# A transformer tower on 8 cores: the high parts of w2 rounded by ScalarE from the loaded w2 instead of by casting DMAs, with new orders on all engines

**Profile.** How to read it: one execution, slowest core, us unless ns; L and a number is a source line. 1 busy time by engine, 2 the same in 40 slices (tenths; PEclk the granted TensorE clock), 3 DMA queues, 4 the chain that set the end, 5 groups by cost and what they waited for, 6 DMA issues and landing times.

```text
span 110.7 us, 2119 instructions; the slowest of 8 cores (109.6 to 110.7 us)
## 1 busy us (share of the span) xinstructions
PE 101.2 (91%) x666; PEld 65.6 (59%) x666; DVE 79.6 (72%) x186; ACT 68.0 (61%) x212; POOL 50.6 (46%) x50
## 2 busy tenths in 40 slices
PE   4973999999999998999999999999999999998980
PEld 3753885737553344545545564666888879555850
DVE  2051324969699999899989999746989799978010
ACT  0321222887999989999999975372482499518100
POOL 2430130000500390594966985999508809990000
PEclk9999999999999999999999999999999999999999
DMA  2381679999999999999999999999999310000202
GB/s 15 62 177 32 166 175 294 273 281 372 330 210 271 296 306 325 309 301 298 293 304 304 310 233 194 289 321 314 352 300 287 122 44 11 0 0 0 95 0 95
DMA packets 15542, 23.13 MB, mean 209 GB/s; under 512 B 1472, under 2 KB 7616, under 8 KB 15532
## 3 DMA queue, kind: packets, MB, share of 16 engines
q1 hardware_dynamic: 10060, 14.25, 46.3%
q0 software_dynamic: 4704, 8.73, 29.1%
q10 hardware_dynamic: 768, 0.03, 0.4%
HBM read 22.48 MB, written 0.52 MB: 208 GB/s over the span
## 4 chain that ended last, share of the span: by engine, by line
PE 61%; POOL 9%; DVE 9%; DMA 8%; ACT 5%; issue 5%; POOLq 1%; ACTq 0%; DVEq 0%
PE scores L700 12%; PE bank L676 10%; PE bank L708 6%; DMA vecs<-emb,idx 5%; PE scores L740 3%; ACT probs L354 3%; PE bank L772 3%; POOL gated L315 3%; DMA idx<-ids 2%; DVE gated L530 2%; PE scores L756 2%; PE scores L757 2%; PE bank L773 2%; POOL w_hi_a L305 2%; PE bank L756 2%
## 5 line engine op out<-in xcount | busy, mean ns | idle before, releaser
L354 ACT ACTIVATE probs<-scores,neg_max 128x256 f32<-128x256 f32 x64 | 29.7, 490 | 2.6 <-DVE neg_max L458 2.2
L458 DVE TENSOR_REDUCE neg_max<-scores 128x4 f32<-128x1024 f32 x16 | 19.4, 1220 | 2.8 <-PE scores L700 2.5
L290 POOL TENSOR_TENSOR w_lo<-w,w_hi 128x512 fp32r<-128x512 f32 (+1 forms) x14 | 18.0, 1303 | 2.2 <-DVE probs L471 2.2
L700 PE MATMUL scores<-k_split,q_all 32*128 32x512 f32 x64 | 16.6, 637 | 0.8 <-ACT probs L354 0.6
L297 POOL DMA_DIRECT2D w_hi<-w_t x6 | 4.6, 776 | 21.2 <-DVE probs L471 21.2
L354 ACT ACTIVATION_READ_ACCUMULATOR probs<-scores,neg_max 128x1 f32 x64 | 14.2, 222 | 0.0
L471 DVE SCALAR_TENSOR_TENSOR probs<-probs,ratio 128x256 f32<-128x256 f32 x32 | 13.7, 479 | 0.1
L756 PE MATMUL bank<-w_lo,q_t 128*128 128x512 f32 (+1 forms) x32 | 12.7, 398 | 0.1
L757 PE MATMUL bank<-w_hi,q_t 128*128 128x512 f32 (+1 forms) x32 | 12.1, 379 | 0.0
L708 PEld LDWEIGHTS bank<-ident,probs 128*128 128x128 f32 x64 | 7.0, 143 | 8.4 <-issue 4.1
L676 PE MATMUL bank<-weights,emb_ct 128*76 128x128 f32 (+1 forms) x64 | 11.8, 328 | 0.0
(11 more groups left out here) (157 smaller groups left out, 186.9 us busy)
## 6 DMA issues: line engine op xcount, KB each, us to landing
w_hi<-w_t POOLq DMA_DIRECT2D x4, 1024.0 KB, 18.0
w<-w_t SPq DMA_DIRECT2D x4, 1024.0 KB, 24.6
weights<-w_t SPq DMA_DIRECT2D x3, 768.0 KB, 29.4
w<-w_t SPq DMA_DIRECT2D x2, 768.0 KB, 34.5
w_hi<-w_t POOLq DMA_DIRECT2D x2, 768.0 KB, 22.5
w_hi_a<-w_t POOLq DMA_DIRECT2D x2, 768.0 KB, 23.4
weights<-wv_t SPq DMA_DIRECT2D x2, 512.0 KB, 13.4
wo<-wo_t SPq DMA_DIRECT2D x1, 1024.0 KB, 16.3
```

The lines of the kernel that those rows point to most:

```text
L290: pool.tensor_tensor(low, raw, high.bitcast(F32), ALU.subtract).then_inc(lo_ok, 1)
L354: activation(probs[:, n % SLOTS, a, :], b[0][:, a * T:(a + 1) * T], ACT.Exp, bias=neg_max[:, n, a:a + 1], accum_out=sums[:, n, a:a + 1]).t ...
L458: vec.tensor_reduce(neg_max[:, 2 * n:2 * n + 2, :].rearrange("p u a -> p (u a)"), scores[n % 2][:, :].rearrange("p (a t) -> p a t", a=4), ...
L700: last = matmul(b[s][:, :], q_all[rows, c, i * P:(i + 1) * P], k_split[rows, c, :, :].rearrange("p a t -> p (a t)"), start=True, stop=True)
```

**Starting point.**

| | us |
|---|---|
| time, median of 3 runs | 115.8 (114.93 to 117.07) |
| profiled execution, its own time | 113.73 |
| its span, slowest core | 110.7 (cores 109.6 to 110.7) |
| TensorE busy in the span | 101.2 (91%) |
| VectorE busy | 79.6 (72%) |
| ScalarE busy | 68.0 (61%) |
| GpSimd busy | 50.6 (46%) |
| DMA traffic | 23.13 MB, mean 209 GB/s |

**Reference program.**

```python
h = emb[x] @ W + b                      # times sqrt(512)
h = h + attention(layernorm(h))         # 16 heads, two softmaxes each, per-head rms norm, then Wo
x1, x3 = split(quant(layernorm(h)) @ w13.T)          # 2 x 1408 columns
inner = rmsnorm(square(relu(x1)) * x3) * norm_w
h = h + quant(inner) @ w2.T             # w2: (512, 1408); out (8, 256, 512), f32
# quant(x): round(x * s) clipped to -128..127, divided by s, with s = 127 / max|x| of the row
```

**Patch.** Four casting DMAs of GpSimd (pieces of 3, 3, 2 and 3 blocks of w2) go. In their place ScalarE makes eleven copies of 128x512, one for each block, from the loaded w2 to the fp32r tile; the subtractions wait for the copy of their block. The lists of all four engines and the bank assignments are new. Besides other exchanges: VectorE's part of the w13 subtractions falls from 10 to 6 and GpSimd's rises from 14 to 18; of the w2 subtractions VectorE has 6 where it had 8; of the six multiplications with norm_b (G3) VectorE has 3 where it had 1; one of the evictions of transposed probabilities, DT 15, goes from ScalarE to VectorE.

```diff
-AV_BANKS = [7, 5, 5, 0, 7]
+AV_BANKS = [7, 5, 1, 5, 2]
@@ PE_ORDER, its end
-... ('U3', (1, 2, 1)), ('DN', (0, 0)), ('IT', (0, 1)), ('DN', (0, 1)), ('DN', (0, 2)), ('IT', (0, 2)), ('DN', (0, 3)), ('DN', (0, 4)), ('IT', (1, 0)), ('IT', (1, 1)), ('IT', (1, 2)), ('DN', (1, 0)), ('DN', (1, 1)), ...]
+... ('U3', (1, 2, 1)), ('IT', (0, 0)), ('IT', (0, 1)), ('DN', (0, 0)), ('DN', (0, 1)), ('DN', (0, 2)), ('IT', (0, 2)), ('DN', (0, 3)), ('IT', (1, 0)), ('DN', (0, 4)), ('IT', (1, 1)), ('DN', (1, 0)), ('IT', (1, 2)), ('DN', (1, 1)), ...]
@@ ACT_ORDER, from the end of attention
-... ('RB', 4), ('HE', 1), ('G1', (0, 0)), ('G3', (0, 0)), ('G1', (0, 1)), ('G1', (0, 2)), ('QT', 1), ('G3', (0, 1)), ...]
+... ('RB', 4), ('G1', (0, 0)), ('HI2', 0), ('HI2', 1), ('G1', (0, 1)), ('HI2', 2), ('HI2', 3), ('G3', (0, 0)), ('HI2', 4), ('QT', 1), ('HI2', 5), ('G1', (0, 2)), ('G3', (0, 1)), ('G3', (0, 2)), ('HI2', 6), ('G1', (1, 0)), ('HI2', 7), ('G3', (1, 0)), ('G1', (1, 1)), ('HI2', 8), ('IM', (0, 0)), ('IM', (0, 1)), ('G1', (1, 2)), ('G3', (1, 1)), ('IT', (0, 0)), ('G3', (1, 2)), ('IM', (0, 2)), ('IT', (0, 1)), ('HI2', 9), ('HI2', 10), ('IM', (1, 1)), ...]
@@ DVE_ORDER: in attention no LO now (before: LO (0, 2) after RT 5, LO (1, 1) after MAX 13); its end
-... ('IA', 1), ('LO2', 9), ('IB', 1), ('I2', (1, 0)), ('I2', (1, 1)), ('I2', (1, 2)), ('Y', 0), ('Y', 1)]
+... ('IA', 1), ('IB', 1), ('I2', (1, 0)), ('LO2', 9), ('LO2', 10), ('I2', (1, 1)), ('I2', (1, 2)), ('Y', 0), ('Y', 1)]
@@ POOL_ORDER, its end
-... ('G3', (1, 0)), ('LO2', 7), ('G3', (1, 1)), ('G3', (1, 2)), ('LO2', 10), ('I1', 1)]
+... ('LO2', 2), ('LO2', 6), ('I1', 0), ('LO2', 8), ('G3', (1, 2)), ('I1', 1)]
@@ GpSimd
                 elif kind == "LO2":
                     m = [n < e for _, e in W2_PIECES].index(True)
                     pool.wait_ge(w2_in[m], 16)
-                    pool.wait_ge(hi2_in[m], 16)
+                    pool.wait_ge(hi2_ok, n + 1)
                     pool.tensor_tensor(w2_lo[:, n, :], w2[:, n, :], w2_hi(n, n + 1)[:, 0, :].bitcast(F32), ALU.subtract).then_inc(lo2_ok, 1)
-                elif kind == "HI2":
-                    k0, k1 = W2_PIECES[n]
-                    if n == 0:
-                        pool.wait_ge(scored, PAIRS)
-                    if k0 == KA:
-                        pool.wait_ge(av_done, TT * NCH)
-                        pool.wait_ge(ssq_done, len(NORMS))
-                    pool.dma_start(w2_hi(k0, k1), w2_t.rearrange("(k p) d -> p k d", p=P)[:, k0:k1, :]).then_inc(hi2_in[n], 16)
@@ ScalarE
+                elif kind == "HI2":
+                    act.wait_ge(w2_in[[n < e for _, e in W2_PIECES].index(True)], 16)
+                    act.wait_ge(scored, PAIRS)
+                    if n >= KA:
+                        act.wait_ge(av_done, TT * NCH)
+                        act.wait_ge(ssq_done, len(NORMS))
+                    activation(w2_hi(n, n + 1)[:, 0, :], w2[:, n, :], ACT.Copy).then_inc(hi2_ok, 1)
@@ VectorE, LO2
-                    dve.wait_ge(hi2_in[m], 16)
+                    dve.wait_ge(hi2_ok, n + 1)
```

More of the change, by code:

```diff
@@ L58 @@
 FLOOR = 1e-5 * float(np.sqrt(EPS))
-PE_ORDER = [('WU', 0), ('ET', 0), ('VT', 0), ('GR', 0), ('GW', (1, 0)), ('YV', 0), ('EM', 0), ('GW', (0, 0)), ('RV', 0), ('GW', (1, 1)), ('QK', 0), ('GW', (0, 1)), ('S', 0), ('S', 1), ('GW', (1, 2)), ('QK', 1), ('GW', (0, 2)), ('S', 2), ('S', 3), ('DT', 0), ('QK', 2), ('GW', (2, 0)), ('QK', 3), ('S', 4), ('DT', 1), ('S', 5), ('GW', (2, 1)), ('S', 6), ('DT', 2), ('V', 0), ('S', 7), ('DT', 3), ('V', 1), ('S', 8), ('DT', 4), ('AV', 0), ('S', 9), ('AV', 1), ('DT', 5), ('S', 10), ('SQ', 0), ('DT', 6), ('AV', 2), ('S', 11), ('DT', 7), ('RB', 0), ('S', 12), ('DT', 8), ('AV', 3), ('S', 13), ('DT', 9), ('SQ', 1), ('WO', (0, 0)), ('WO', (0, 1)), ('DT', 10), ('S', 14), ('RB', 1), ('DT', 11), ('S', 15), ('AV', 4), ('AV', 5), ('WO', (0, 2)), ('SQ', 2), ('DT', 12), ('WO', (0, 3)), ('DT', 13), ('RB', 2), ('DT', 14), ('AV', 6), ('EM', 1), ('DT', 15), ('WO', (1, 0)), ('SQ', 3), ('AV', 7), ('WO', (1, 1)), ('QT', 0), ('RB', 3), ('SQ', 4), ('U1', (0, 0, 0)), ('U1', (0, 0, 1)), ('RB', 4), ('WO', (1, 2)), ('U3', (0, 0, 0)), ('U3', (0, 0, 1)), ('WO', (1, 3)), ('U1', (0, 1, 0)), ('U1', (0, 1, 1)), ('U3', (0, 1, 0)), ('U1', (0, 2, 0)), ('U1', (0, 2, 1)), ('U3', (0, 1, 1)), ('QT', 1), ('U3', (0, 2, 0)), ('U3', (0, 2, 1)), ('U1', (1, 0, 0)), ('U3', (1, 0, 0)), ('U1', (1, 0, 1)), ('U3', (1, 0, 1)), ('U1', (1, 1, 0)), ('U1', (1, 1, 1)), ('U3', (1, 1, 0)), ('U3', (1, 1, 1)), ('U1', (1, 2, 0)), ('IT', (0, 0)), ('U1', (1, 2, 1)), ('U3', (1, 2, 0)), ('U3', (1, 2, 1)), ('DN', (0, 0)), ('IT', (0, 1)), ('DN', (0, 1)), ('DN', (0, 2)), ('IT', (0, 2)), ('DN', (0, 3)), ('DN', (0, 4)), ('IT', (1, 0)), ('IT', (1, 1)), ('IT', (1, 2)), ('DN', (1, 0)), ('DN', (1, 1)), ('DN', (1, 2)), ('DN', (1, 3)), ('DN', (1, 4))]
@@ L62 @@
-ACT_ORDER = [('ET', 0), ('VT', 0), ('GR', 0), ('LM', 1), ('GE', (1, 0)), ('GE', (0, 0)), ('HE', 0), ('QE', 0), ('GE', (1, 1)), ('GE', (0, 1)), ('EXP', 0), ('EXP', 1), ('EXP', 2), ('QE', 1), ('EXP', 3), ('GE', (1, 2)), ('GE', (0, 2)), ('DT', 0), ('EXP', 4), ('QE', 2), ('EXP', 5), ('EXP', 6), ('EXP', 7), ('QE', 3), ('GE', (2, 0)), ('DT', 1), ('EXP', 8), ('EXP', 9), ('EXP', 10), ('GE', (2, 1)), ('EXP', 11), ('DT', 2), ('EXP', 12), ('EXP', 13), ('DT', 3), ('EXP', 14), ('EXP', 15), ('DT', 4), ('EXP', 16), ('EXP', 17), ('DT', 5), ('US', 0), ('EXP', 18), ('EXP', 19), ('DT', 6), ('EXP', 20), ('EXP', 21), ('DT', 7), ('EXP', 22), ('EXP', 23), ('RB', 0), ('DT', 8), ('US', 1), ('EXP', 24), ('EXP', 25), ('DT', 9), ('EXP', 26), ('DT', 10), ('EXP', 27), ('RB', 1), ('DT', 11), ('EXP', 28), ('EXP', 29), ('US', 2), ('EXP', 30), ('DT', 12), ('EXP', 31), ('DT', 13), ('RB', 2), ('DT', 14), ('US', 3), ('L1', 0), ('DT', 15), ('L3', 0), ('US', 4), ('QT', 0), ('RB', 3), ('RB', 4), ('HE', 1), ('G1', (0, 0)), ('G3', (0, 0)), ('G1', (0, 1)), ('G1', (0, 2)), ('QT', 1), ('G3', (0, 1)), ('G3', (0, 2)), ('G1', (1, 0)), ('IM', (0, 0)), ('G1', (1, 1)), ('G3', (1, 0)), ('IM', (0, 1)), ('IT', (0, 0)), ('G3', (1, 1)), ('G1', (1, 2)), ('IM', (0, 2)), ('G3', (1, 2)), ('IT', (0, 1)), ('IT', (0, 2)), ('IM', (1, 1)), ('IM', (1, 2)), ('IT', (1, 0)), ('IT', (1, 1)), ('IT', (1, 2))]
@@ L63 @@
-DVE_ORDER = [('EC', 0), ('LM', 0), ('LM', 1), ('LN', 0), ('VS', 0), ('QE', 0), ('MAX', 0), ('MAX', 1), ('QE', 1), ('RT', 0), ('MIX', 0), ('RT', 1), ('MAX', 2), ('MAX', 3), ('QE', 2), ('MIX', 1), ('QE', 3), ('MAX', 4), ('RT', 2), ('MAX', 5), ('MIX', 2), ('MIX', 3), ('MAX', 6), ('RT', 3), ('M0', 0), ('MIX', 4), ('MAX', 7), ('VE', 0), ('VE', 1), ('MAX', 8), ('RT', 4), ('MIX', 5), ('MAX', 9), ('MIX', 6), ('MIX', 7), ('MS', 0), ('MAX', 10), ('M0', 1), ('RT', 5), ('LO', (0, 2)), ('MAX', 11), ('MIX', 8), ('MIX', 9), ('MAX', 12), ('RT', 6), ('AT', 0), ('MIX', 10), ('MS', 1), ('MAX', 13), ('LO', (1, 1)), ('M0', 2), ('MIX', 11), ('MAX', 14), ('RT', 7), ('AT', 1), ('MIX', 12), ('MAX', 15), ('MIX', 13), ('MS', 2), ('RT', 8), ('MIX', 14), ('L1', 0), ('RT', 9), ('MIX', 15), ('AT', 2), ('L2', 0), ('LO', (2, 3)), ('M0', 3), ('MS', 3), ('L3', 0), ('LO', (3, 0)), ('M0', 4), ('LO', (3, 1)), ('MS', 4), ('LI', 0), ('LO', (3, 2)), ('AT', 3), ('LO', (4, 0)), ('LO', (4, 1)), ('AT', 4), ('LO', (4, 3)), ('G2', (0, 0)), ('L1', 1), ('L2', 1), ('L3', 1), ('LO', (5, 0)), ('G2', (0, 1)), ('G3', (0, 0)), ('LI', 1), ('I0', 0), ('G2', (0, 2)), ('GA', (0, 0)), ('LO2', 1), ('GA', (0, 1)), ('I1', 0), ('GA', (0, 2)), ('IA', 0), ('LO2', 2), ('IB', 0), ('G2', (1, 0)), ('LO2', 3), ('I2', (0, 0)), ('LO2', 4), ('LO2', 5), ('G2', (1, 1)), ('LO2', 6), ('GA', (1, 0)), ('I2', (0, 1)), ('G2', (1, 2)), ('I0', 1), ('I2', (0, 2)), ('LO2', 8), ('GA', (1, 1)), ('I1', 1), ('GA', (1, 2)), ('IA', 1), ('LO2', 9), ('IB', 1), ('I2', (1, 0)), ('I2', (1, 1)), ('I2', (1, 2)), ('Y', 0), ('Y', 1)]
@@ L64 @@
-POOL_ORDER = [('LN', 0), ('HI', 0), ('GO', 3), ('HI', 1), ('HI', 2), ('GO', 10), ('HI', 3), ('LO', (0, 0)), ('LO', (0, 1)), ('HI', 4), ('MS', 0), ('LO', (0, 3)), ('HI', 5), ('GO', 20), ('LO', (1, 0)), ('GO', 21), ('LO', (1, 2)), ('MS', 1), ('LO', (1, 3)), ('HI2', 0), ('HI2', 1), ('HI2', 2), ('MS', 2), ('LO', (2, 0)), ('L1', 0), ('GO', 31), ('LO', (2, 1)), ('MS', 3), ('LO', (2, 2)), ('MS', 4), ('LO', (3, 3)), ('LO', (4, 2)), ('LO', (5, 1)), ('LO', (5, 2)), ('LO', (5, 3)), ('HI2', 3), ('L1', 1), ('G3', (0, 1)), ('G3', (0, 2)), ('LO2', 0), ('I1', 0), ('G3', (1, 0)), ('LO2', 7), ('G3', (1, 1)), ('G3', (1, 2)), ('LO2', 10), ('I1', 1)]
```

(8 more changed lines are left out.)

**After the run.** Faster: a run takes 1.2% less time than it did.

The changed kernel takes 113.26 us (median of 7 runs, 112.88 to 113.35) where the kernel before takes 114.93 us (median of 7, 113.87 to 117.07); the ratio is 0.988, 95% interval 0.983 to 0.993. That is 1.2% faster, about 1.4 us, and inside the range that was forecast. In some executions the cores of one die ran longer at a lower granted clock; every ratio in this document leaves such executions out, so it need not be the quotient of the medians beside it.

A forecast was written before the change was run, and what follows sets the result against it. Several engines at once pace attention until about 70 us, then TensorE is the bound. 115.8 - 0.7 (attention) - 0.6 (end) - 0.2 (other exchanges) = 114.3 us, within 112.4 to 116.9.

The forecast's parts named there:

- The second tile's scale comes about 1.2 us earlier; I count -0.6.: At the end: a GpSimd w2 subtraction of 1.24 us leaves the scale's path; VectorE's subtractions 9 and 10 follow; -0.6 us.
- VectorE loses two subtractions in attention, half of 1.3 us: -0.7.: In attention: VectorE loses two subtractions of 0.65 us, half counted since ScalarE paces as well; -0.7 us.
- No wait for the DMAs shows, so by itself it is worth nothing: Casting DMA traffic: removing 2.88 MB, 12% of the traffic, is by itself worth about nothing, as no wait for it shows.
- the copies fit: Behind 70 us: eleven ScalarE copies, 6.6 us in all, fit where ScalarE is idle 13.7 of 30 us.
- The strongest way to the other side: From about 74 us: late raw w2 stalls ScalarE, TensorE lacks banks some 4 us; 119 us; slower by over 2% given 0.13.
- The other exchanges -0.2.: Remaining exchanges of order in the engines' lists, taken together as -0.2 us.

**Why the prediction came out right in total, and in which of its terms it was wrong.**

The forecast was 114.3 us from 115.8, a ratio of 0.987; measured was a ratio of 0.988 (0.983 to 0.993). In plain microseconds the medians are 113.3 and 114.9; the forecast started from 115.8, the median of the first three runs of the kernel before. The total held in part by luck: 0.7 us was counted for a step that gave nothing visible, and the end gave more than was counted.

**Main cause.** The gain comes from the new lists, above all from their end. With the end of the lists put back in the changed kernel, the time from the first scores matmul to the last w2 matmul is 89.2 us; with the new end it is 88.4, and before the change 89.6. So 0.8 of the 1.2 us hang on that exchange: GpSimd no longer does a w2 subtraction between the last product with norm_b and the power, and TensorE's transposes of tile 2 stand between the last matmuls of tile 1, where TensorE waits 0.15 us for them instead of 0.41. The substitution itself, eleven ScalarE copies for four casting DMAs, gave nothing by itself: put alone into the old kernel it left 89.6 us. And with the casting DMAs put back into the changed kernel, the time from the last w13 matmul to the last w2 matmul was 13.3 us, against 13.1 in the changed kernel and 13.9 with the old end of the lists: the gain at the end came without the copies.

**"The second tile's scale comes about 1.2 us earlier; I count -0.6."** The mechanism was right and the scale's step was too small. Behind the last w13 matmul it comes after 4.6 us where it was 6.4, so 1.8 us sooner. In the two traces the last gate product starts 0.45 us nearer to that matmul, the last product with norm_b takes 1.02 us on GpSimd for 1.53, the subtraction's 1.25 us are gone and the power takes 0.66 us for 0.99; that makes 2.5 us for GpSimd, of which VectorE's own maxima, now the last to come, let 1.8 through. Undoing the exchange costs 0.8 us where 0.6 was counted (in that run GpSimd stood 1.00 us for a copy besides, so 0.8 may be the upper side). But it is no gain of its own: the same exchange put into the old kernel brought the scale 1.0 us forward and the end not at all (13.9 us where it was 13.8), because TensorE stood 1.33 us in front of its first transpose. So it needs something else of the new lists, which in the changed kernel bring the scale 0.8 us nearer still (4.6 us behind the last w13 matmul for 5.4); which of their exchanges does that wasn't tried alone.

**"VectorE loses two subtractions in attention, half of 1.3 us: -0.7."** This is the step that failed. With the two subtractions moved to GpSimd in the old kernel, the last exponential ended 0.9 us later (46.5 us behind the first scores matmul for 45.6), and in a worse slot, ahead of an rms power, the time up to the last w13 matmul grew by 1.7 to 2.2 us at full clock. The prediction took VectorE's busy time as half of what paces attention, and put no price on the same two subtractions on GpSimd. The runs show that a subtraction on GpSimd goes together with longer steps on VectorE: single steps of 0.16 and 0.48 us took 1.24 and 1.48 us beside one. In the changed kernel the last exponential ends even 0.4 us later than before (46.0 us behind the first scores matmul, 45.6 before), so attention itself gave nothing by then. The changed kernel is 0.5 us faster up to the last w13 matmul, of which 0.2 is only one group of transpositions that moved behind it. TensorE's idle time in this stretch fell from 1.1 to 1.2 us to 0.6 to 0.7 on the eight cores; a wait of 0.25 us for one of GpSimd's rms powers is among what went. Which exchange gave the other 0.3 us isn't settled.

The Trainium skill, page "SBUF — State Buffer", section "SBUF: two separate sides", says that VectorE and GpSimd share a port pair under an exclusive lock, which goes to whichever starts first, a GpSimd operation or a VectorE operation in a two-port mode or with two SBUF inputs (the latter only against a GpSimd operation that reads SBUF), for the whole instruction. The traces agree where VectorE's step began 0.05 us behind GpSimd's subtraction and ended with it (1.24 us for 0.16). They differ in the changed kernel with the casting DMAs back: there a VectorE subtraction began while GpSimd issued a DMA, 0.33 us ahead of GpSimd's run of subtractions, and took 4.66 us on one core and 6.9 us on six, so it was held through several GpSimd operations and not through one. In the changed kernel itself the same VectorE subtraction began 1.1 us behind the start of the same run of five on GpSimd (70.84 to 76.22 us) and took 0.55 us, no longer than usual. There the measurement stands, and what decides between the two outcomes isn't shown.

**"No wait for the DMAs shows, so by itself it is worth nothing", "the copies fit".** Right, and shown: put alone into the old kernel they changed neither the time up to the last w13 matmul (75.8 us) nor that from there to the last w2 matmul (13.8 us), and no copy stood waiting for its data. The raw w2 did land sooner (24.6 us behind its issue for 29.4, traffic over some 8 us earlier). The strongest way to the other side, ScalarE standing still in front of the copies until w2 lands, did occur in the changed kernel, but only in small: 1.06 us on one core and 1.90 us on another, and both cores have the same 88.4 us from the first scores matmul to the last w2 matmul as the rest. So the copies had some slack on this side, and the cost of 4 us never came.

**"The other exchanges -0.2."** A guess without a row behind it; the 0.3 us left open above is what answers to it.

What stays open: whether the new lists need the copies ahead of the last w13 matmul. With the casting DMAs back in them the kernel took 118.8 us, but with a collision of one VectorE subtraction with GpSimd (4.66 to 6.88 us for 0.55) where the fourth DMA was issued; other places weren't tried.

**What to carry to other kernels.**

An engine's idle time is no free place for work when it shares something with the engine that paces: before moving work from VectorE to GpSimd, look at what VectorE does beside it, and look in the trace for steps that take several times their usual time. An order change at the end pays only if every part of it is in reach: here a scale that came 1.0 us sooner gave nothing in the old lists, and one that came 1.9 us sooner gave 0.8 in the new ones. When measured times spread by more than the effect, read distances between fixed points within each core; for most kernels here they agreed within 0.1 us over eight cores, and they told apart kernels that the timing couldn't.

**What the runs showed of the hardware that was not expected.**

The slowest core of the changed kernel isn't slow by anything that the change does. Cores 0 and 7 of the same execution, before attention:

```profile
core 0: us, PE busy (x) PEld busy (x) DVE busy (x) ACT busy (x) POOL busy (x), PEclk, DMA share, GB/s
8.00:12.00 4.00, 2.08 (x19) 1.74 (x20) 0.81 (x6) 1.03 (x4) 0.90 (x1) 0.98 0.18 36
12.00:16.00 4.00, 4.00 (x19) 3.54 (x18) 0.63 (x2) 0.65 (x3) 1.44 (x2) 0.59 0.75 207
...
core 7: us, PE busy (x) PEld busy (x) DVE busy (x) ACT busy (x) POOL busy (x), PEclk, DMA share, GB/s
8.00:12.00 4.00, 3.05 (x31) 2.98 (x32) 1.34 (x7) 0.99 (x5) 0.00 (x0) 1.00 0.36 109
12.00:16.00 4.00, 4.00 (x27) 3.06 (x26) 1.33 (x4) 1.42 (x4) 1.53 (x2) 1.00 0.94 234
```

On core 0, where TensorE was busy only 2.08 of 4 us and DMA brought 36 GB/s, the granted clock was 0.59 in the next 4 us, between its two levels of 1.2 and 2.4 GHz; the first scores matmul came at 19.2 us where core 7 had it at 16.2. That 3.0 us is nearly the whole difference of the two spans (111.4 and 108.3 us), and more than twice what the change gave. By an estimate from these rows the clock has about half of it (4 us at 0.59 are 1.6 us lost), and the idle time before has the rest. In all seven executions of the changed kernel at least one core had a mean clock below 0.99, and in twelve of the fifteen executions of the kernel before that ran beside the experiments, so it isn't tied to this change; but it decides which core is the slowest.

A VectorE step that runs beside GpSimd's subtractions can lose far more than its own length: the same subtraction of 0.55 us took 4.66 us on one core, 5.71 us on another and 6.9 us on the other six of one execution, with the casting DMAs put back into the changed kernel. In the changed kernel itself it took 0.55 us, inside the same run of five subtractions on GpSimd. VectorE's and GpSimd's rows there, on core 7:

```profile
71.90 0.55 DVE L536 TENSOR_TENSOR w_lo<-w,w_hi 128x384 fp32r<-128x384 f32 x1
70.84 5.38 POOL L290 TENSOR_TENSOR w_lo<-w,w_hi 128x384 fp32r<-128x384 f32 x5
```
